# MLP hidden activations rounded to 8 bits by a converting transfer issued from GpSimd, with the second MLP matmul moved in TensorE's order

**Trace summary.** One profiled execution on the slowest core, in us unless ns is written; L12 is line 12 of the kernel. 1 busy time (PEld: TensorE's weight loads), 2 busy tenths in 40 slices (PEclk: granted clock), 3 DMA queues, 4 the chain that ended last, 5 costly groups with the idle time before them and its releaser, 6 DMA issues.

```text
span 7011.3 us, 233100 instructions
## 1 busy us (share of the span) xinstructions
PE 5745.2 (82%) x60782; PEld 4483.9 (64%) x60782; DVE 6422.4 (92%) x21679; ACT 5290.5 (75%) x14314; POOL 4909.3 (70%) x7537
## 2 busy tenths in 40 slices
PE   5888888888888888888888888888888888888887
PEld 3666666666666666666666666666666666666666
DVE  4999999999999999999999999999999999999987
ACT  3777777777777777777777777777777777777777
POOL 7767766777777777767677777677776777776754
PEclk9999999999999999999999999999999999999998
DMA  2222222222222222222222222222222322222221
GB/s 63 87 87 85 88 86 83 88 85 88 86 85 86 87 87 87 87 85 85 87 88 86 87 86 85 87 87 86 86 86 84 88 85 88 86 85 86 87 74 61
DMA packets 520252, 594.32 MB, mean 85 GB/s; under 512 B 69072, under 2 KB 445104, under 8 KB 518864
## 3 DMA queue, kind: packets, MB, share of 16 engines
q1 hardware_dynamic: 518864, 577.85, 27.4%
HBM read 340.48 MB, written 116.79 MB: 65 GB/s over the span
## 4 chain that ended last, share of the span: by engine, by line
DVE 35%; issue 23%; PE 15%; ACT 10%; POOL 6%; DMA 4%; SPq 4%; DVEq 3%; POOLq 1%; ACTq 0%
PE bank L821 5%; DVE sel L644 5%; DVE gain L729 4%; DVE att_h L738 4%; DVE att L732 4%; PE bank L857 4%; ACT xg L467 3%; DVE hb L657 3%; DVE selt L721 2%; ACT vs L518 2%; DMA xr<-in_x 2%; DVE top L632 2%; DVE vals L637 2%; ACT prt L467 2%; PE bank L918 2%
## 5 line engine op out<-in xcount | busy, mean ns | idle before, releaser
L408 POOL TENSOR_TENSOR z<-y,b2q 128x384 f16<-128x384 f16 x576 | 525.8, 913 | 1571.0 <-ACT y L467 1571.0
L467 ACT ACTIVATE hq<-hb 128x512 fp8e5<-128x512 f16 x1728 | 1070.7, 622 | 263.9 <-DVE hb L657 262.5
L821 PE MATMUL bank<-sel,nx_u 128*102 128x384 f16 x4608 | 971.1, 360 | 328.9 <-issue 244.3
L783 PE MATMUL bank<-xg,bilin 102*102 102x128 f32 x6912 | 991.5, 280 | 0.7 <-ACT xg L467 0.7
L467 ACT ACTIVATE h<-bank 128x512 f16<-128x512 f32 x1728 | 972.5, 600 | 4.5 <-PE bank L810 1.3
L821 PEld LDWEIGHTS bank<-sel,nx_u 128*102 128x102 f16 x4608 | 595.9, 139 | 588.5 <-issue 414.8
L644 DVE TENSOR_TENSOR sel<-iota,pos_t 128x768 f16<-128x768 f16 x1152 | 898.5, 818 | 0.0
L783 PEld LDWEIGHTS bank<-xg,bilin 102*102 102x102 f32 x6912 | 809.5, 169 | 60.4 <-issue 1.3
L657 DVE TENSOR_SCALAR hb<-h,b1q 128x512 f16<-128x512 f16 x1728 | 837.9, 486 | 6.1 <-ACT h L467 6.1
L795 PE MATMUL bank<-gs,xg 102*64 102x81 f32 x13824 | 756.3, 245 | 16.0 <-issue 16.0
L884 PE MATMUL bank<-selt,att_h 128*32 128x256 f16 x3456 | 305.5, 284 | 566.1 <-DVE att_l L741 566.0
(11 more groups left out here) (97 smaller groups left out, 15264.9 us busy)
## 6 DMA issues: line engine op xcount, KB each, us to landing
pos_b<-pos_scratch SPq DMA_DIRECT2D x1152, 192.0 KB, 3.4
nx_u<-nx SPq DMA_DIRECT2D x576, 204.0 KB, 2.2
xr<-in_x SPq DMA_DIRECT2D x1152, 96.0 KB, 2.4
out<-xr SPq DMA_DIRECT2D x1152, 96.0 KB, 2.2
pos_scratch<-posr SPq DMA_DIRECT2D x72, 48.0 KB, 1.7
w1f<-in_w_t SPq DMA_DIRECT2D x1, 144.0 KB
w2f<-in_w_t SPq DMA_DIRECT2D x1, 144.0 KB
iota<-in_iota SPq DMA_DIRECT2D x1, 96.0 KB
```

The lines of the kernel that those rows point to most:

```text
L408: nc.gpsimd.tensor_tensor(z16[:], y16[:], b2q[:].unsqueeze(1).broadcast_to([128, 4, C]), ALU.add)\
L467: nc.scalar.activation(dst, src, ACT.Copy, saturate=False if dst.dtype == f8 else None).then_inc(done, 1)
L783: last = T.matmul(bank[k][0:CX, n * 2 * KEEP:(n + 1) * 2 * KEEP], bilin[:, h, :], by_window[:, h % 2, :, h // 2, :], start=True, stop=True)
L821: last = T.matmul(bank[k][0:CX, 0:HEADS * KEEP], nx_u[:, n % 2, 2 * k + n // 2, :], sel[:, k, n // 2].rearrange("p j h -> p (j h)"), start ...
```

**Starting point.**

- time, median of 3 runs: 7018.84 us (7011.66 to 7020.41)
- span of the profiled execution: 7011.3 us
- VectorE (DVE) busy: 6422.4 us (92%)
- TensorE matmul (PE) busy: 5745.2 us (82%)
- ScalarE (ACT) busy: 5290.5 us (75%)
- GpSimd (POOL) busy: 4909.3 us (70%)
- SyncE's transfers: 27.4% of the 16 DMA engines' time
- chain of waits that ended last: DVE 35%, issue 23%, PE 15%, ACT 10%, POOL 6%, DMA 4%

**Task.**

```python
q_mul = lambda x: _float_quantize(x, 5, 2)
q_acc = lambda x: _float_quantize(x, 5, 10)

def _qlinear(x, W, b):
    y = q_acc(jnp.einsum('bsk,nk->bsn', q_mul(x), q_mul(W)))
    return q_acc(y + q_mul(b))
h = jax.nn.relu(_qlinear(x, W1, b1))     # 96 -> 384
y = _qlinear(h, W2, b2)                  # 384 -> 96

x = x + _L0_conv_ref(_ln_c(x), Wr, Wqkv, Wo, projW, projb)   # attention over 16x16 windows, 6 heads, top 64 of 256 tokens
t = t + _L0_ffn_ref(_ln_t(t), W1, b1, W2, b2)                # t: the tokens of x
```

**Patch.** Three calls of ScalarE in each slot, which write `hq` from `hb`, go. In their place GpSimd issues one transfer from `hb` to `hq` that changes the type from f16 to 8 bits. It waits for the last of the three `hb` parts and for the second layer of the unit before, and it stands between the high and the low part of `nx` in GpSimd's order. TensorE's second layer moves from its place ahead of the transposes of `pr` to behind the second `bilinear`. ScalarE's `y16` moves from ahead of the first `keys` to behind the second.

```diff
--- before.py
+++ after.py
@@ -387,6 +387,14 @@
                 prior(pool, pos_out, 16 * f)
                 apart(pool)
                 nc.gpsimd.tensor_copy(posr[:], posm[:].rearrange("r (n e) -> r e n", e=2)).then_inc(posr_done, 1)
+
+            def quantize_hidden(c):
+
+                pool.wait_ge(hb_done[2], c + 1)
+                prior(pool, y2_done, c)
+                apart(pool)
+                nc.gpsimd.dma_start(hq[:].rearrange("p k n -> p (k n)"),
+                                    hb[:].rearrange("p k n -> p (k n)")).then_inc(hq_ready, 16)
 
             def slot(z, on, s=None, q=None, i=None, r=None, f=None, a=None, p=None):
                 if s is not None:
@@ -454,10 +462,14 @@
                     hi, lo = (at(nx, n, NRING)[:, :, k].rearrange("p o t c -> p (o t) c")[:, :, 0:C] for k in range(2))
                     nc.gpsimd.tensor_tensor(xn[:], xc[:], scale, ALU.mult).then_inc(xn_done, 1)
                     nc.gpsimd.tensor_tensor(hi, xc[:], scale, ALU.mult).then_inc(nh_done, 1)
+                    if "C" in on:
+                        quantize_hidden(z - LEAD - 3)
                     pool.wait_ge(nh_done, n + 1)
                     pool.wait_ge(xn_done, n + 1)
                     apart(pool)
                     nc.gpsimd.tensor_tensor(lo, xn[:], hi, ALU.subtract).then_inc(split_done, 1)
+                elif "C" in on:
+                    quantize_hidden(z - LEAD - 3)
 
             schedule(pool, slot)
 
@@ -491,12 +503,6 @@
                     act.wait_ge(h_done[k], c + 1)
                     prior(act, hb_done[k], c)
                     evac(h16[:, k, :], bank[6 + k % 2][:], h_evac[k])
-
-                def squeezed(k):
-                    act.wait_ge(hb_done[k], c + 1)
-                    prior(act, y2_done, c)
-                    apart(act)
-                    evac(hq[:, k], hb[:, k], hq_ready)
 
                 if s is not None:
                     act.wait_ge(lg_evac, (s + 1) * GU)
@@ -524,10 +530,6 @@
                     act.wait_ge(xt2_done, c + 1)
                     apart(act)
                     evac(xq[:], bank[5][0:C, :], xq_ready)
-                if "E" in on:
-                    act.wait_ge(y2_done, e + 1)
-                    prior(act, z_done, e)
-                    evac(y16[:].rearrange("p t c -> p (t c)"), bank[7][:, 0:4 * C], y2_evac)
                 if "A" in on:
                     keys(0)
                 if "P" in on or "D" in on:
@@ -538,6 +540,10 @@
                     nc.scalar.activation(est[:], lnv[:], ACT.Exp, scale=-0.5).then_inc(est_done, 1)
                 if "A" in on:
                     keys(1)
+                if "E" in on:
+                    act.wait_ge(y2_done, e + 1)
+                    prior(act, z_done, e)
+                    evac(y16[:].rearrange("p t c -> p (t c)"), bank[7][:, 0:4 * C], y2_evac)
                 if "C" in on:
                     hidden(0)
                     hidden(1)
@@ -550,8 +556,6 @@
                 if "B" in on:
                     act.wait_ge(at_done, b + 1)
                     evac(ats[0:C, :], bank[4][0:C, :], at_evac)
-                if "C" in on:
-                    squeezed(0)
                 if "Q" in on:
                     act.wait_ge(lgt_done, z + 1)
                     prior(act, lg_done, z)
@@ -572,16 +576,12 @@
                     prior(act, mask_done, i)
                     evac(vals[:].rearrange("r (n e) -> r e n", e=2),
                          bank[3][0:ROWS, 0:TOK].rearrange("r (e n) -> r e n", e=2), vals_ready)
-                if "C" in on:
-                    squeezed(1)
                 if "Q" in on:
                     act.wait_ge(lg_done, z + 1)
                     if "R" in on or s is not None or q is not None or i is not None:
                         act.wait_ge(ex_done, (z - GU) // GU + 1)
                     dst = logit[:, bass.ds(z % GU * 2, 2)].rearrange("p w e h -> p (w e) h")
                     evac(dst, bank[5][:, 128:256].rearrange("p (t m) -> p t m", t=4)[:, :, 0:HEADS], lg_evac)
-                if "C" in on:
-                    squeezed(2)
 
             schedule(act, slot)
 
@@ -652,7 +652,7 @@
                 u, b, d, c = (z - LEAD - k for k in range(4))
 
                 def biased(k):
-                    prior(dve, hq_ready, 3 * c)
+                    prior(dve, hq_ready, 16 * c)
                     dve.wait_ge(h_evac[k], c + 1)
                     V.tensor_scalar(hb[:, k, :], h16[:, k, :], b1q[:, k:k + 1], 0.0, ALU.add, ALU.max)\
                         .then_inc(hb_done[k], 1)
@@ -829,14 +829,6 @@
                         last = T.matmul(bank[5][0:C, t * 128:(t + 1) * 128], xn2[:, t, :], ident8[:],
                                         start=True, stop=True)
                     last.then_inc(xt2_done, 1)
-                if "E" in on:
-                    pe.wait_ge(hq_ready, 3 * e + 3)
-                    apart(pe)
-                    for t in range(4):
-                        for k in range(3):
-                            last = T.matmul(bank[7][:, t * C:(t + 1) * C], hq[:, k, t * 128:(t + 1) * 128],
-                                            w2q[:, k, :], start=k == 0, stop=k == 2)
-                    last.then_inc(y2_done, 1)
                 if "B" in on:
                     pe.wait_ge(pr_done, b + 1)
                     if f is not None and "R" in on:
@@ -859,6 +851,14 @@
                     last.then_inc(o_done, 1)
                 if "A" in on:
                     bilinear(u, 1)
+                if "E" in on:
+                    pe.wait_ge(hq_ready, 16 * e + 16)
+                    apart(pe)
+                    for t in range(4):
+                        for k in range(3):
+                            last = T.matmul(bank[7][:, t * C:(t + 1) * C], hq[:, k, t * 128:(t + 1) * 128],
+                                            w2q[:, k, :], start=k == 0, stop=k == 2)
+                    last.then_inc(y2_done, 1)
                 if "C" in on:
                     first_layer(c, 0)
                     first_layer(c, 1)
```

**Estimate beforehand.** The prediction took VectorE to bound the kernel before; the new ring through GpSimd would exceed its room by 0.5 us in each of 605 slots, about 300 us, giving 7320 us, with a range of 6990 to 7750 us.

**Effect.** New time over old: 1.136, so slower.

The changed kernel takes 7965.16 us (median of 4 runs, 7937.55 to 8016.37), against 7017.52 us before in the same comparison. The ratio is 1.136, with a 95% interval of 1.132 to 1.140. The profiled execution took 7951.13 us, with a span of 7949.0 us. TensorE's mean granted clock was 0.845, where it was 0.959 before.

What follows compares the result with a forecast made beforehand.

Steps and rivals of the forecast that it cites:

- VectorE bounds the kernel before, and the 1.87 us a slot taken from ScalarE bring next to nothing: VectorE, busy 92% of the span, sets the pace; three calls off ScalarE, 75% busy, directly gain next to nothing.
- The ring and its parts, 8.7 us and the transfer: Through GpSimd: second layer 0.67 us, y16 0.49, z16 to nx's end 7.38; with handovers about 8.7, plus issue to landing.
- The transfer takes most likely 3.4 us: GpSimd's converting transfer, reading 384 KB and writing 192 KB, takes 3 to 4 us from issue to landing, most likely 3.4.
- the 2.9 us of room: Time left for the transfer per slot over a group, less GpSimd's own extra work; ordinary slots leave 2.2 us.
- Slots with extra work absorb part of the ring's excess: Longer slots, averaging 11.96 us with those included, leave some 2.9 us over a group; a transfer under that is absorbed.
- The sum ends with the ring's excess, and TensorE is taken at its durations of before: The transfer's excess, 0.5 us in each of 605 slots, adds about 300 us; second layer counted at 0.67 us.
- The strongest way to the other side: The transfer lands within 2.5 us, VectorE stays the bound, freed ScalarE shortens extra-work slots: 6990 us; faster by over 0.2%: chance 0.15.

**Why the prediction was wrong.**

The main cause of the outcome is a closed ring through GpSimd. GpSimd issues the converting transfer near the end of its slot. The second layer of the next slot waits for it, `y16` waits for that layer, and GpSimd starts its next slot with `z16`, which waits for `y16`. One turn takes 12.4 us, where VectorE had allowed 10.89 us. With the transfer issued two GpSimd calls earlier and all else kept, the kernel took 7017.83 us, no different from before (ratio 0.9996, 0.998 to 1.001). With `z16` and `xr` placed behind the transfer it took 7091.72 us. With nothing but the new order of the second layer and of `y16`, and no transfer, it took 7076.62 us. Of the 948 us that the changed kernel lost, at most some 550 us are this ring at the clock of before, and at least some 400 us come from TensorE's lower granted clock, which fell from 0.959 to 0.845: with four matmuls added in TensorE's wait the clock was 0.958 and the kernel took 7562.93 us.

Point by point:

- *VectorE bounds the kernel before, and the 1.87 us a slot taken from ScalarE bring next to nothing: right in what it says of ScalarE.* With the ring short enough, the transfer and the relieved ScalarE ended at the time of before. Against the kernel with the new order alone (7076.62 us) they were 59 us better, which the order had cost. VectorE was busy for 10.71 of 10.89 us in an ordinary slot before.
- *The ring and its parts, 8.7 us and the transfer: right.* In an ordinary slot after they measure 0.67, 0.49 and 7.45 us with 0.12 us of handovers, 8.73 us.
- *The transfer takes most likely 3.4 us: a little low.* It landed in 3.5 us by the page, but the second layer starts 3.69 us after the issue began. Against the 2.9 us of room that is 0.8 us a slot, 605 x 0.8 = 480 us, not 300 us.
- *Slots with extra work absorb part of the ring's excess: about right.* With four matmuls added in TensorE's wait, which held its clock at 0.958, the kernel took 7562.93 us and lost 550 us, near those 480 us and far from the 1.52 us that each ordinary slot grew by, which times 605 is 920 us. In that kernel the three slots of a group that had been longest took 14.44, 12.75 and 12.89 us on average, against 14.87, 12.84 and 12.58 us before: they hardly grew.
- *The sum ends with the ring's excess, and TensorE is taken at its durations of before: this is the step that failed.* The prediction had no term for TensorE's clock. It took TensorE's durations from the trace before, where the mean granted clock was 0.959. In 190 of 365 slots (1500 to 6500 us) TensorE waits for the transfer, for 1.9 us on average (355.0 us in all), and the clock fell to 0.845. In a slot at a clock of 0.68 TensorE's matmuls were busy for 13.79 us, against 9.77 us in one at 1.00. TensorE, which had slack within the ring at full clock, becomes the longer path: the 157 slots below a clock of 0.75 have a median of 14.7 us, the 176 at 0.99 or more one of 12.4 us. The four matmuls added in the wait brought the clock to 0.958 and the time from 7965.16 to 7562.93 us, so about 402 us of the loss or more hang on the clock. They are what carried the time from inside the range (6990 to 7750 us) to above it. Not all of the fall need come from the waits for the transfer: with the new order alone the clock was 0.918 to 0.936.
- *The strongest way to the other side, a transfer that lands within 2.5 us and a time of 6990 us: did not happen.* The transfer landed in 3.5 us. The loss could be avoided all the same, by taking two GpSimd calls out from between `z16` and the issue; that gave back the time of before and nothing beyond it.

The Trainium skill, "DMA: Bandwidth & Descriptors", section "Anatomy of one DMA — SWDGE (gpsimd) path", fits a transfer issued from GpSimd by 2.0 us plus its bytes over 436 GB/s. As an estimate from that page, 192 KB give 2.45 us and the 384 KB read give 2.9 us; the trace has 3.5 us, so here the measurement stands above the page.

**What to carry to other kernels.**

When work moves to another engine or a queue, follow its result around until it comes back to the same engine, and add up that ring: the latency of a transfer costs nothing while the ring is shorter than the bound of the slot, and once it is longer, what it is longer by is lost in each slot that has no room of its own. The place of the issue within the issuing engine's order then counts as much as the transfer itself; here 1.6 us of order were worth 947 us. If a new wait falls on TensorE, price TensorE's whole slot at the lower clock too: here waits of 1.4 to 2.3 us went with a fall of the mean clock from 0.959 to 0.845, and slots at the lower clock took some 2.3 us more than the ring.

**What the runs showed of the hardware that was not expected.**

Some VectorE calls changed their duration though the change did not touch them. Three groups of VectorE, before:

```profile
L657 DVE TENSOR_SCALAR hb<-h,b1q 128x512 f16<-128x512 f16 x1728 | 837.9, 486 | 6.1 <-ACT h L467 6.1
L741 DVE TENSOR_TENSOR att_l<-att,att_h 128x192 f16<-128x192 f32 x576 | 591.1, 1026 | 19.8
L729 DVE TENSOR_TENSOR gain<-rcp,val 128x6 f32<-128x6 f32 x576 | 378.8, 658 | 19.8
```

And the same groups after:

```profile
L657 DVE TENSOR_SCALAR hb<-h,b1q 128x512 f16<-128x512 f16 x1728 | 1242.5, 719 | 755.4 <-ACT h L479 754.7
L741 DVE TENSOR_TENSOR att_l<-att,att_h 128x192 f16<-128x192 f32 x576 | 208.0, 361 | 20.0
L729 DVE TENSOR_TENSOR gain<-rcp,val 128x6 f32<-128x6 f32 x576 | 99.0, 172 | 19.8
```

`gain`, on 128x6 elements, took 0.658 us on average before and 0.172 us after, and `att_l` 1.026 and 0.361 us, while `hb` went from 0.486 to 0.719 us. What changed is which GpSimd call runs beside them: before, `gain` and `att_l` fell on `z16` and the calls behind it, and now those start later and fall on `hb`. In the trace after, 565 of the 576 `gain` calls have no GpSimd call beside them and took 0.166 us on average; in the trace before, none of them was alone.

The transfer is not the reason. With only the new order of the second layer and of `y16`, and no transfer, the groups already are:

```profile
L657 DVE TENSOR_SCALAR hb<-h,b1q 128x512 f16<-128x512 f16 x1728 | 1290.4, 747 | 280.7 <-ACT h L467 280.0
L741 DVE TENSOR_TENSOR att_l<-att,att_h 128x192 f16<-128x192 f32 x576 | 231.1, 401 | 20.0
L729 DVE TENSOR_TENSOR gain<-rcp,val 128x6 f32<-128x6 f32 x576 | 97.1, 169 | 19.9
```

And with the transfer kept and `z16` and `xr` at the end of GpSimd's slot, `att_l` is back at 0.999 us. So the durations follow GpSimd's timing. For `gain` and `att_l`, which each read two tensors, this agrees with the Trainium skill, "SBUF — State Buffer", section "Who interferes with whom", by which a VectorE instruction with two SBUF inputs contends with a GpSimd instruction that reads SBUF. `hb`, which reads one tensor and a bias per partition, slows as well: in the trace after it took 0.34 to 0.35 us beside GpSimd's small calls `rstd` and `sq` and 0.86 us beside `xr`. No run isolates how. All in all VectorE's busy time in an ordinary slot fell only from 10.71 to 10.52 us, so this explains nothing of the loss.
